# State-space scan: input drives made on GpSimd instead of VectorE, weighed states stored by state, ScalarE's copies in pairs; a small root moved within a step of local attention

## What was changed

In the scan, the eight VectorE multiplications a chunk that made the drives are gone. TensorE spreads B into the same two PSUM banks that C uses in turn, ScalarE copies B to SBUF as it copies C (two copies behind each group of decays, where one stood), and GpSimd makes a chunk's drives with two multiplications ahead of its clip. The sums over states have a bank of their own, `bY`, and are copied two chunks later than the chunk in which ScalarE runs, one later than before. GpSimd stores the weighed states with the state outermost, so that TensorE reads each state's 256 values in one piece. `u` (`dt*x`) is stored by time, and the scan's result goes to `dt`'s storage instead of `u`'s. In the local attention, the root's 13 small VectorE instructions move from the head of step 3 to behind the first rotation, key copy and sums of that step.

```diff
@@ -643,7 +643,7 @@
                     if (n, at) == (2, 1):
                         past(dve, s_mean, it)
                         tt(xc[:], xf[:], bW[:], ALU.subtract).then_inc(s_xc, 1)
-                    if (n, at) == (3, 0):
+                    if (n, at) == (3, 1):
                         past(dve, s_var, it)
                         rsqrt_psum(nc, dve, s_rf, (it - 1) * ROOT_STEPS, bW[:, 0:T4], 1e-5, bW[:, 8:8 + T4],
                                    bW[:, 16:16 + T4], bW[:, 24:24 + T4], rstd[:])
@@ -996,11 +996,15 @@
                     ts(dt[:, bass.ds(b + h * B, 1)].rearrange("p a t -> p (a t)"), re[:, h], 1e-4, 10.0, ALU.max, ALU.min).then_inc(s_dt, 1)
                 for h in range(NH):
                     dve.wait_ge(s_dt, 1 + b * 2 + h + 1)
-                    tt(u[:, bass.ds(b + h * B, 1)].rearrange("p a t -> p (a t)"), dt[:, bass.ds(b + h * B, 1)].rearrange("p a t -> p (a t)"),
+                    tt(u[:, :, bass.ds(b + h * B, 1)].rearrange("p t a -> p (t a)"), dt[:, bass.ds(b + h * B, 1)].rearrange("p a t -> p (a t)"),
                        xis[:, h], ALU.mult).then_inc(s_u, 1)
 
 
 def build_ssm_scan(nc, alog, ident_d, dt, u, bc):
 
 
 
@@ -1022,24 +1026,35 @@
 
         QT = 4
         NQ = TC // QT
+        NU = NS // SU
         A = sb("n_A", [P, NS])
         idn = sb("n_idn", [P, P])
         dB = [sb(f"n_dB{i}", [P, TC * W_]) for i in range(2)]
         H = [sb(f"n_H{i}", [P, TC * W_]) for i in range(2)]
-        hC = sb("n_hC", [P, TC * W_])
+        hC = sb("n_hC", [P, NS, TC * HB])
         Cs = [sb(f"n_Cs{i}", [P, TC * NS * B]) for i in range(2)]
+        Bs = sb("n_Bs", [P, TC * NS * B])
         gate = sb("n_gate", [P, 1])
         dA = [ps(f"n_dA{i}", (P, QT * W_)) for i in range(2)]
         mt = ps("n_mt", (P, 2 * W_))
-        bB = [ps(f"n_bB{i}") for i in range(2)]
-        bX = ps("n_bX")
-        s_c, s_a, s_bB, s_bC, s_dA, s_dB, s_cl = (sem(n) for n in ("n_c", "n_a", "n_sB", "n_sC", "n_sA", "n_sdB", "n_cl"))
-        s_m, s_s, s_h, s_Cs, s_hC, s_y, s_ye = (sem(n) for n in ("n_m", "n_s", "n_h", "n_sCs", "n_shC", "n_y", "n_ye"))
-        NU = NS // SU
-        assert NU == NQ
+        bS = [ps(f"n_bS{i}") for i in range(2)]
+        bY = ps("n_bY")
+        s_c, s_a, s_dA, s_dB, s_cl = (sem(n) for n in ("n_c", "n_a", "n_sA", "n_sdB", "n_cl"))
+        s_sp, s_cp = sem("n_sp"), sem("n_cp")
+        s_m, s_s, s_h, s_hC, s_y, s_ye = (sem(n) for n in ("n_m", "n_s", "n_h", "n_shC", "n_y", "n_ye"))
+        assert NU == 4 and NQ == 4
         HC0 = 2
+        SP = 2 * NU
         floor = math.exp(-20.0)
         block = ctx.enter_context(nc.Block())
+        def spread_c(k, v):
+            return SP * (k + 1) + v
+        def spread_b(k, v):
+            return SP * (k - 1) + NU + v if not isinstance(k, int) or k > 1 else NU * k + v
 
         @block.sync
         def _(sp):
@@ -1053,62 +1068,42 @@
             mul = nc.tensor.matmul
             pe.wait_ge(s_c, 1 + 32)
 
-            def spread(k, row, bank, v, done):
+            def spread(k, row, j, v):
+                if not isinstance(j, int) or j > 1:
+                    pe.wait_ge(s_cp, 1 + j - 1)
                 for i in range(SU):
                     s = row + v * SU + i
-                    w = mul(bank[:, i * TC * B:(i + 1) * TC * B], idn[:, s:s + 1].broadcast_to([P, P]),
+                    w = mul(bS[v % 2][:, i * TC * B:(i + 1) * TC * B], idn[:, s:s + 1].broadcast_to([P, P]),
                             bc[:, bass.ds(k * TC, TC), :].rearrange("p t b -> p (t b)"), start=True, stop=True)
-                w.then_inc(done, 1)
-            def drives(k, kw, v, wait=True):
-                if wait:
-                    pe.wait_ge(s_dB, 1 + kw * NU + v - 1)
-                spread(k, 0, bB[v % 2], v, s_bB)
-            def mixes(k, kw, v, emptied, wait=True):
-                if wait:
-                    pe.wait_ge(s_Cs, 1 + kw * NU + v)
-                    pe.wait_ge(s_ye, 1 + emptied)
-                spread(k, NS, bX, v, s_bC)
+                w.then_inc(s_sp, 1)
 
             def states(k):
-                pe.wait_ge(s_Cs, 1 + (k + 3) * NU - 1)
                 pe.wait_ge(s_hC, 1 + HC0 + k + 1)
+                pe.wait_ge(s_ye, 1 + k)
                 for s in range(NS):
-                    w = mul(bX[:, 0:TC * HB], idn[:], view(hC[:])[:, :, :, s], start=s == 0, stop=s == NS - 1)
+                    w = mul(bY[:, 0:TC * HB], idn[:], hC[:, s], start=s == 0, stop=s == NS - 1)
                 w.then_inc(s_y, 1)
 
-            for v in range(NU):
-                drives(0, 0, v, v > 1)
-            for v in range(NU):
-                mixes(0, 0, v, 0, v > 0)
-            drives(1, 1, 0)
-            drives(1, 1, 1)
-            mixes(1, 1, 0, 0)
-            drives(1, 1, 2)
-            mixes(1, 1, 1, 0)
-            drives(1, 1, 3)
-            mixes(1, 1, 2, 0)
-            drives(2, 2, 0)
-            mixes(1, 1, 3, 0)
-            drives(2, 2, 1)
-            with pe.Fori(1, NCH) as k:
-                kn, k2 = (k + 1) % NCH, (k + 2) % NCH
-                mixes(kn, k + 1, 0, k - 1)
-                drives(kn, k + 1, 2)
-                mixes(kn, k + 1, 1, k - 1)
-                drives(kn, k + 1, 3)
-                mixes(kn, k + 1, 2, k - 1)
-                states(k - 1)
-                drives(k2, k + 2, 0)
-                mixes(kn, k + 1, 3, k)
-                drives(k2, k + 2, 1)
-            pe.wait_ge(s_Cs, 1 + (NCH + 1) * NU)
-            pe.wait_ge(s_hC, 1 + HC0 + NCH)
-            for s in range(NS):
-                w = mul(bX[:, 0:TC * HB], idn[:], view(hC[:])[:, :, :, s], start=s == 0, stop=s == NS - 1)
-            w.then_inc(s_y, 1)
+            def chunk(k, old):
+                k2 = (k + 2) % NCH
+                for v in range(2):
+                    spread(k, NS, spread_c(k, v), v)
+                if old:
+                    states(k - 2)
+                for v in range(2, NU):
+                    spread(k, NS, spread_c(k, v), v)
+                for v in range(NU):
+                    spread(k2, 0, spread_b(k + 2, v), v)
+            for k in range(2):
+                for v in range(NU):
+                    spread(k, 0, spread_b(k, v), v)
+            chunk(0, False)
+            chunk(1, False)
+            with pe.Fori(2, NCH) as k:
+                chunk(k, True)
+            states(NCH - 2)
+            states(NCH - 1)
 
         @block.scalar
         def _(act):
@@ -1126,59 +1121,98 @@
 
             def sums(k):
                 act.wait_ge(s_y, 1 + k + 1)
-                f(u[:, :, bass.ds(k * TC, TC)], bX[:, 0:TC * HB].rearrange("p (t g) -> p g t", t=TC), ACT.Copy)\
+                f(dt[:, :, bass.ds(k * TC, TC)], bY[:, 0:TC * HB].rearrange("p (t g) -> p g t", t=TC), ACT.Copy)\
                     .then_inc(s_ye, 1)
 
-            def mixes(kw, i, v):
-                act.wait_ge(s_bC, 1 + kw * NU + v + 1)
+            def copied(dst, j, v):
+                act.wait_ge(s_sp, 1 + j + 1)
+                f(dst[:].rearrange("p (t s b) -> p t s b", t=TC, s=NS)[:, :, v * SU:(v + 1) * SU],
+                  bS[v % 2][:].rearrange("p (s t b) -> p t s b", s=SU, t=TC), ACT.Copy).then_inc(s_cp, 1)
+            def copied_c(k, i, v):
                 if v == 0:
-                    act.wait_ge(s_hC, 1 + HC0 + kw - 1)
-                f(Cs[i][:].rearrange("p (t s b) -> p t s b", t=TC, s=NS)[:, :, v * SU:(v + 1) * SU],
-                  bX[:].rearrange("p (s t b) -> p t s b", s=SU, t=TC), ACT.Copy).then_inc(s_Cs, 1)
-            def chunk(k, i, first):
-                for q in range(NQ):
-                    act.wait_ge(s_m, 1 + k * TC + q * QT)
-                    decays(k if q < NQ - 1 else (k + 1) % NCH, (q + 1) % NQ)
-                    if q == NQ - 1 and not first:
-                        sums(k - 1)
-                    mixes(k + 1, 1 - i, q)
+                    act.wait_ge(s_hC, 1 + HC0 + k - 1)
+                copied(Cs[i], spread_c(k, v), v)
+            def copied_b(k, v):
+                if v == 0 and (not isinstance(k, int) or k > 0):
+                    act.wait_ge(s_dB, 1 + k)
+                copied(Bs, spread_b(k, v), v)
+            def chunk(k, i, old=True, last=False):
+                act.wait_ge(s_m, 1 + k * TC)
+                decays(k, 1)
+                copied_c(k, i, 0)
+                copied_c(k, i, 1)
+                act.wait_ge(s_m, 1 + k * TC + QT)
+                decays(k, 2)
+                copied_c(k, i, 2)
+                copied_c(k, i, 3)
+                act.wait_ge(s_m, 1 + k * TC + 2 * QT)
+                decays(k, 3)
+                if old:
+                    sums(k - 2)
+                copied_b(k + 2, 0)
+                copied_b(k + 2, 1)
+                if not last:
+                    act.wait_ge(s_m, 1 + k * TC + 3 * QT)
+                    decays(k + 1, 0)
+                copied_b(k + 2, 2)
+                copied_b(k + 2, 3)
 
             decays(0, 0)
-            for v in range(NU):
```

(68 more changed lines are left out.)

## What the kernel has to compute

```python
def step(h, ins):                       # 512 steps in order, h: (8, 256, 16)
    dt_t, B_t, C_t, x_t = ins
    dA = jnp.exp(jnp.clip(dt_t[:, :, None] * A, -20.0, 0.0))
    dBu = jnp.clip(dt_t[:, :, None] * B_t[:, None, :] * x_t[:, :, None], -10.0, 10.0)
    h = jnp.clip(h * dA + dBu, -100.0, 100.0)
    y_t = jnp.einsum('bds,bs->bd', h, C_t)
    return (h, y_t)
...
xn = (x - mu) / jnp.sqrt(var + 1e-05) * g + bln      # in each local layer
```

## The kernel as it stood

| what | value |
|---|---|
| median time (3 runs) | 6183.51 us (6175.67 to 6191.33) |
| profiled execution: time, span | 6212.88 us, 6211.1 us |
| mean granted TensorE clock, share of full speed | 0.894 |
| busy PE / DVE / ACT / POOL, whole span | 83% / 73% / 62% / 46% |
| page, slices 33 to 37 of 40 (scan): busy tenths PE, DVE, ACT, POOL | 6, 8, 6 to 7, 4 |

### Its profile

The page is one execution under the profiler, slowest core; times in us unless marked ns, Lnnn a source line. Parts: engine busy times, 40 slices in busy tenths (PEclk is TensorE's granted clock), DMA queues, the critical chain, the costliest instruction groups (busy, mean ns, idle before and its releaser), DMA issues. The chain is left out here.

```text
span 6211.1 us, 137521 instructions
## 1 busy us (share of the span) xinstructions
PE 5147.1 (83%) x44336; PEld 3439.2 (55%) x44336; DVE 4505.2 (73%) x9193; ACT 3832.5 (62%) x12862; POOL 2863.8 (46%) x3602
## 2 busy tenths in 40 slices
PE   7997899999999999999999999999997556666665
PEld 6775555555555555555555555555554135555554
DVE  4442777777777777777777777777773368888864
ACT  5563566666666666666666666666663456777650
POOL 0000655655565555655655566556552024444430
PEclk8886999999999999999999999999997667777766
DMA  0001111121112111121112111211111100000002
GB/s 16 13 13 52 49 44 44 50 60 49 44 46 58 53 46 44 49 62 46 46 51 59 48 45 50 57 51 44 49 46 36 51 16 0 0 0 0 0 12 84
DMA packets 215676, 245.78 MB, mean 40 GB/s; under 512 B 18281, under 2 KB 195570, under 8 KB 214002
## 3 DMA queue, kind: packets, MB, share of 16 engines
q1 hardware_dynamic: 215026, 237.48, 13.8%
HBM read 38.22 MB, written 16.78 MB: 9 GB/s over the span
## 5 line engine op out<-in xcount | busy, mean ns | idle before, releaser
L829 POOL TENSOR_TENSOR rot<-mm 128x512 f32<-128x512 f32 x768 | 1080.6, 1417 | 683.9 <-DVE mm L601 683.9
L705 ACT ACTIVATE Pm<-bS,nm 128x96 f32<-128x96 f32 x3072 | 994.9, 340 | 1.1 <-DVE nm L567 0.5
L823 POOL TENSOR_TENSOR rot<-rot,ir 128x1024 f32<-128x1024 f32 x384 | 790.7, 2080 | 18.9 <-POOL ir L147 7.4
L754 ACT ACTIVATE qT<-bM 128x512 f32<-128x512 f32 x384 | 229.3, 597 | 814.1 <-PE bM L464 814.1
L417 PEld LDWEIGHTS bO<-PT,Vb 96*64 96x64 f32 x12288 | 434.8, 141 | 488.4 <-ACT PT L719 347.5
L464 PE MATMUL bM<-idn,rot 128*128 128x128 f32 x3072 | 516.6, 293 | 200.2 <-DVE kT L627 117.9
L1122 ACT ACTIVATE n_dA<-ssm_dt,n_A 128x64 f32 (+1 forms) x2064 | 614.5, 355 | 97.2 <-DVE n_mt L1212 97.0
L705 ACT ACTIVATION_READ_ACCUMULATOR Pm<-bS,nm 128x1 f32 x3072 | 634.6, 207 | 0.0
L417 PE MATMUL bO<-PT,Vb 96*64 96x64 f32 x12288 | 542.4, 232 | 85.6 <-ACT PT L719 82.5
L464 PEld LDWEIGHTS bM<-idn,rot 128*128 128x128 f32 x3072 | 353.1, 146 | 388.1 <-DVE kT L627 184.6
L738 ACT ACTIVATE sq<-bA 128x512 f32<-128x512 f32 x384 | 228.7, 596 | 525.2 <-PE bA L429 525.2
(11 more groups left out here) (247 smaller groups left out, 11179.2 us busy)
## 6 DMA issues: line engine op xcount, KB each, us to landing
Vb<-Vn SPq DMA_DIRECT2D x192, 384.0 KB, 4.1
Vb<-Vn SPq DMA_DIRECT2D x192, 256.0 KB, 3.9
Vb<-Vn SPq DMA_DIRECT2D x192, 96.0 KB, 3.9
Wqk<-f_wqk SPq DMA_DIRECT2D x6, 1024.0 KB, 5.7
xq<-xT SPq DMA_DIRECT2D x48, 128.0 KB, 2.8
xw<-xT SPq DMA_DIRECT2D x48, 128.0 KB, 3.2
xf<-xT SPq DMA_DIRECT2D x48, 128.0 KB, 2.3
xq<-xT SPq DMA_DIRECT2D x48, 127.8 KB, 3.0
```

The lines of the kernel that those rows point to most:

```text
L705: w = f(Pm[:, n % 2, i], bS[:, half * 512 + k * KB:half * 512 + (k + 1) * KB], ACT.Exp, bias=nm[:, n % 2, i:i + 1], scale=1.0, accum_out=s ...
L823: tt(a, a, inv.unsqueeze(3).broadcast_to([P, T4, HG, DH]), ALU.mult).then_inc(s_kn, 1)
L829: tt(rot[:, par, j], mm[:, j % 2, 0], mm[:, j % 2, 1], ALU.add).then_inc(s_rope, 1)
```

## On the chip

Change in run time: -4.3%.

The changed kernel takes 5916.0 us (median of 4 runs, 5910.55 to 5922.3) against 6185.19 us for the kernel before on the same chip: a ratio of 0.9566, with a 95% interval of 0.955 to 0.9583.

A forecast was written before the change was run, and what follows sets the result against it. VectorE paces the scan before (30.68 us a chunk), ScalarE after (25.7): 32 x (30.68 - 25.7) = 159 us gained, some 10 us lost at start and `u` store, root zero; 6035 us predicted, between 5985 and 6105.

The forecast's parts named there:

- the root's move: Local attention, step 3: the root moves from a gap into busy time, mostly hidden by the wait for scores; zero, within 40 us.
- the 0.36 us gap: Local attention: the rotation behind the root ended its wait on ScalarE's squares, not on the root.
- the scan's new limit: Scan: ScalarE's decays and copies, 23.9 us plus the copy of the sums, become the limit; 25.7 us a chunk.
- the wait for TensorE: Scan: ScalarE's copies wait on TensorE, whose queue has the summing over states between the spreads; 1.5 us a chunk.
- the 10 us allowed: Scan: some 10 us lost to a longer start through ScalarE and GpSimd and to storing `u` with a stride.
- The feared other side: Scan: GpSimd's multiplications above 6.7 us instead of 4.525; at 7.2 us the kernel takes about 6250 us; slower, chance 0.08.

## Afterwards

### Why the prediction had the direction right and the size wrong

The kernel became faster by 269 us, from 6185.19 to 5916.0 us; 148 us were forecast, with a range that ended 69 us above the measured time. Two causes make the gain: the scan's chunk fell from 30.6 to 24.2 us (204.5 us over 32 chunks), and the 47 timed iterations of the local stage lost 92.7 us because the root no longer holds back a key copy for which TensorE stood still. Some 20 us went back at the edges of the scan. Taken by itself, the root's 92.7 us would have put the time near 5942 us, outside the range; the 45.5 us by which the scan gained more than forecast would have left it near 5990, inside.

**The step that failed: the root's move was counted as zero, within 40 us.** It was worth about 92 us. The forecast read the 0.36 us gap ahead of the first rotation in step 3, which the trace puts down to ScalarE's squares, as a sign that the root sat in a gap and that its place cost nothing. That reading was wrong. The squares which this rotation needs (of `bA`) had ended at 2036.77 us, the root ended at 2038.72 and the rotation began at 2039.09; the squares named as the releaser are those of the next tile (`bB`, begun at 2038.41). The rotation and the key copy behind it simply ran 2.3 us late. What fills the 0.36 us is not shown; after the change, with no root ahead of it, the same gap stands before this rotation. The forecast also looked only at what follows on VectorE, and not at who waits for the bank that the key copy empties. TensorE did, for 2.61 us in the iteration shown (117.9 us in the whole run), and its granted clock was 0.66 in the 4.9 us behind that wait, after 1.00 ahead of it. After the change that wait is 0.33 us and the clock stays at 1.00. The Trainium skill says on the page "TensorE: Matmul & The Clock Gate", section "What's actually happening", that an idle TensorE goes back to half its clock and gets the full one only after it has been busy again; this trace agrees, with 0.66 in the 4.9 us behind the wait and 1.00 in the 4.0 us after these.

The main measurement: with the root alone put back, the changed kernel took 6007.56 us, 91.6 us more, and TensorE's wait for key copies rose from 21.5 to 118.0 us. With the root between the rotation and the key copy it took 6022.32 us and the wait was 134.1 us, so the late key copy is the cause and not the late rotation. In both kernels the granted clock behind such a wait was low again (0.68 and 0.50 over 4.9 us). Of the 2.0 us that an iteration gained, the rows of the one iteration shown give both parts: TensorE's waits in this stretch fell by 0.94 us (2.61 to 0.33, with 0.45 and 0.89 us of new waits for the root and the second key copy), and three groups of TensorE instructions at the lower clock gave back 1.52 us (0.99 to 0.66, 1.12 to 0.69 and 1.92 to 1.16 us). That is 2.46 us, of which 2.0 arrive. How much of the 92 us the clock alone is worth was not tried.

**Right in kind, mis-sized: the scan's new limit.** The forecast said that VectorE's chain sets the pace before, that ScalarE's decays and copies set it after, and that a chunk would take 25.7 us. ScalarE is the limit: in the trace VectorE, once the scan has started, waits for no other engine but for ScalarE's decays, and one more ScalarE copy behind each group of decays lengthened the scan by 40.6 us (the whole kernel by 46.7). But a chunk takes 24.2 us. The forecast added the durations of ScalarE's instructions end to end, while a group of decays and two copies overlap and take 5.68 us instead of 5.98, four times a chunk; and the wait for TensorE, put at 1.5 us, is 1.1 us (36.6 us over 32 chunks). The scan gained 204.5 us instead of 159.

**Where the scan's gain comes from.** A chunk of the kernel before was 16 x 1.39 us of recurrence, 8 x 0.8 us of drives and 1.8 us in which VectorE waited for B's spread (58.6 us over 32 chunks): 30.5 us. Taking out the drives and the wait leaves 22.2 us, and ScalarE stops the gain at 24.2. When eight multiplications of 0.68 us were put back on VectorE, one input from PSUM, a step with one took 1.85 us, the chunk 26.2 us, and the kernel 5976.87 us: VectorE's chain of 25.9 us set the pace again. So the gain comes from VectorE's chain, which no longer holds the drives and the wait that belonged to them. How the 6.4 us a chunk divide between the two is not shown: taken in this order the wait is worth 1.8 us and the drives' time 4.6, but the drives' time alone would already bring the chunk to 24.1 us, where ScalarE stops it. Neither was tried by itself, nor was the separate bank for the sums over states, and the load put back was smaller than the old drives.

**Parts that did nothing or cost.** The layout of the weighed states by state is worth nothing: laid out by time again, the kernel took 5928.9 us and the scan 775.4 us against 775.6. The edges of the scan cost more than the 10 us allowed: 17.6 us ahead of the scan's first clip, of which 16 x 0.33 = 5.3 us are the strided store of `u` (1.01 us instead of 0.685), 7.7 us are the longer start through ScalarE and GpSimd, and the rest has no cause shown; and 2.4 us behind the scan. The feared other side, GpSimd's multiplications above 6.7 us, did not come: they take 4.52 us.

### What to carry to other kernels

When work moves within a step, look not only at what stands behind it on its own engine but at which engine waits for the buffer that the delayed instruction frees; here, behind a wait of 2.6 us, TensorE also ran at a lower clock. Before an idle time is taken as free, check that the named releaser is the instruction which the code waits for, by its tile, and see when that one really ended. When an engine becomes the limit, price its sequence from start to start in a stretch where it runs without a gap, not by adding durations.

### What the runs showed of the hardware that was not expected

VectorE's multiplication of 128x512 values with both inputs in SBUF took 0.68 us while GpSimd was idle and, in one chunk, 3.1 to 4.4 us while GpSimd worked. It was held back rather than slowed: each of the five long ones there ended 0.5 to 0.6 us behind the end of the GpSimd instruction that was running when it began (the first at 5520.82 us, GpSimd's next instruction began at 5520.24), less than the 0.68 us that it takes alone. With one input in PSUM it took a mean of 0.677 us although GpSimd worked through most of each chunk. The Trainium skill names this sharing on the page "GPSIMD Engine Reference", section "1. Specifications": the engines contend where a VectorE instruction has two SBUF inputs. The trace agrees. Drives kept on VectorE with B copied to SBUF would have had two such inputs; what they would have cost was not tried.

GpSimd's multiplications were indifferent to the length of their runs (4.52 us for 2048 values, with one operand in runs of eight or of 128), and TensorE's sums over states to a stride of 64 bytes (7.07 us for 32 instructions either way).
